# SyncE's store of a graph unit's raw rows, six steps behind its load in place of four

### Which function is being tuned?

```python
def reference(x, adj, gnn_W, gnn_b, Wr, br, ln_g, ln_b, W1, b1, W2, b2):
    # graph layer, on layernorm(x); degree d = adj.sum(-1)
    norm_adj = adj * d**-0.5 [:, :, None] * d**-0.5 [:, None, :]
    x = x + relu(norm_adj @ (layernorm(x) @ gnn_W.T + gnn_b))
    # experts, on layernorm(x)
    xt = layernorm(x).reshape(16384, 128)
    top_p, top_idx = top_k(softmax(xt @ Wr + br), 2)
    weights = top_p / top_p.sum(-1)
    y[e] = gelu((norm(xt) * ln_g[e] + ln_b[e]) @ W1[e] + b1[e]) @ W2[e] + b2[e]
    return x + sum(weights * y[top_idx])
```

### What does the change do?

SyncE's loop takes its store from a new stage constant, STORE = 6, in place of TURN = 4; the store of unit t-6 stands in step t, and the loop has two steps more at its end. The other engines use TURN as before.

```diff
-        STAT1, XD, GNN, SUM, STAT2, TURN, LOGITS, SCALED = 0, 1, 2, 3, 5, 4, 5, 7
+        STAT1, XD, GNN, SUM, STAT2, TURN, LOGITS, STORE, SCALED = 0, 1, 2, 3, 5, 4, 5, 6, 7
...
                 if t.active[0]:
                     u, m, r = t.unit(0)
                     ge(sp, x1_ok, u - RING_A + 1)
                     sp.dma_start(x_in[:, r], pick(x_u, u)).then_inc(x_ld[r], 16)
                     ge(sp, adjT_ps, u - RING_A + 1)
                     sp.dma_start(adj_in[:, r], pick(adj_u, u)).then_inc(adj_ld[r], 16)
-                if t.active[TURN]:
-                    u, m, r = t.unit(TURN)
+                if t.active[STORE]:
+                    u, m, r = t.unit(STORE)
                     ge(sp, x1_ok, u + 1)
                     sp.dma_start(pick(rows_u, u)[:, :, 0:D], x1[:, r]).then_inc(rows_st[r], 16)
...
-            steps(sp, RING_A, UNITS, TURN, step)
+            steps(sp, RING_A, UNITS, STORE, step)
```

### What does the profiler show before the change?

The page is one execution under the profiler, slowest core; times in us unless marked ns, Lnnn a source line. Parts: engine busy times, 40 slices in busy tenths (PEclk is TensorE's granted clock), DMA queues, the critical chain, the costliest instruction groups (busy, mean ns, idle before and its releaser), DMA issues.

```text
span 722.1 us, 24959 instructions
## 1 busy us (share of the span) xinstructions
PE 632.5 (88%) x9138; PEld 598.7 (83%) x9138; DVE 558.0 (77%) x1791; ACT 531.9 (74%) x950; POOL 488.2 (68%) x446
## 2 busy tenths in 40 slices
PE   3767777777756859999999999999999999999996
PEld 2666777767414649999999999999999999999996
DVE  6577777787899967777777777777777777777775
ACT  3978778778766837777777777777777777777773
POOL 8988777878840065777676766767677676777753
PEclk9999999999975579999999999999999999999999
DMA  4255546456509411111121111111111111112210
GB/s 153 78 142 149 160 132 174 131 146 191 188 1 12 5 39 38 47 49 46 45 50 47 48 44 46 46 44 50 45 47 45 49 45 45 50 47 49 35 18 1
DMA packets 55296, 50.13 MB, mean 69 GB/s; under 512 B 23824, under 2 KB 40358, under 8 KB 55190
## 3 DMA queue, kind: packets, MB, share of 16 engines
q1 hardware_dynamic: 44626, 29.63, 19.1%
q0 software_dynamic: 9920, 18.90, 11.3%
q10 hardware_dynamic: 644, 0.12, 0.1%
HBM read 31.57 MB, written 18.81 MB: 70 GB/s over the span
## 4 chain that ended last, share of the span: by engine, by line
PE 66%; issue 9%; DMA 8%; DVE 7%; POOL 6%; ACT 3%; SPq 1%; POOLq 0%; DVEq 0%; ACTq 0%
PE banks L834 59%; DMA x_in<-in_x 5%; PE banks L802 3%; POOL x L485 3%; PE banks L841 2%; DVE stats L912 2%; DMA w_f<-in_w 1%; POOL y L478 1%; PE banks L765 1%; DVE mv L918 1%; SPq L345 1%; DMA gnn_b_col<-in_gnn_b 1%; DVE r_slot L1061 1%; DMA adj_in<-in_adj 1%; DMA tile_row<-token_rows,list_i 1%
## 5 line engine op out<-in xcount | busy, mean ns | idle before, releaser
L1176 DVE TENSOR_TENSOR hid_l<-banks,hid_h 128x1024 f16<-128x1024 f32 x155 | 189.7, 1224 | 93.9 <-ACT banks L682 93.9
L834 PE MATMUL banks<-xh,wts 128*128 128x128 f16 x2480 | 235.2, 220 | 2.3 <-DVE xl L1142 2.3
L680 ACT ACTIVATE hid_h<-banks 128x1024 f16<-128x1024 f32 x155 | 158.6, 1023 | 104.6 <-PE banks L834 104.6
L834 PE MATMUL banks<-wts,hid_h 128*128 x2480 | 233.0, 219 | 0.0
L535 POOL DMA_INDIRECT out<-result,list_i x155 | 157.0, 1013 | 100.9 <-DVE result L1153 100.6
L834 PE MATMUL banks<-wts,hid_l 128*128 x1240 | 223.7, 219 | 0.0
L834 PE MATMUL banks<-xl,wts 128*128 128x128 f16 x1240 | 217.7, 220 | 0.0
L527 POOL DMA_INDIRECT tile_row<-token_rows,list_i x155 | 160.1, 1033 | 83.5 <-issue 83.5
L834 PEld LDWEIGHTS banks<-xh,wts 128*128 x2480 | 198.5, 98 | 2.8 <-DVE xl L1142 2.8
L834 PEld LDWEIGHTS banks<-wts,hid_h 128*128 128x128 f16 x2480 | 190.5, 98 | 1.8
L682 ACT ACTIVATE banks<-banks 128x1024 f32<-128x1024 f32 x155 | 156.2, 1008 | 5.0
(11 more groups left out here) (193 smaller groups left out, 892.4 us busy)
## 6 DMA issues: line engine op xcount, KB each, us to landing
x_in<-in_x SPq DMA_DIRECT2D x32, 256.0 KB, 3.1
adj_in<-in_adj SPq DMA_DIRECT2D x32, 256.0 KB, 3.5
token_rows<-x SPq DMA_DIRECT2D x32, 256.0 KB, 3.4
tile_row<-token_rows,list_i POOLq DMA_INDIRECT x155, 2.7
out<-result,list_i POOLq DMA_INDIRECT x155, 2.3
w_f<-in_w SPq DMA_DIRECT2D x2, 1024.0 KB, 7.3
token_rows<-scales SPq DMA_DIRECT2D x1, 256.0 KB, 26.7
gnn_w_in<-in_gnn_w ACTq DMA_DIRECT2D x1, 64.0 KB, 3.1
```

The lines of the kernel that those rows point to most:

```text
L680: act.activation(hid_h[:, u % 3], z, ACT.Gelu, scale=1.0 / WSCALE).then_inc(hh_ok, 1)
L834: last = pe.matmul(out, stationary, moving, start=start, stop=stop)
L1176: dve.tensor_tensor(hid_l[:, u % 3], z_u, hid_h[:, u % 3], ALU.subtract).then_inc(hl_ok, 1)
```

### What were the times without the change?

| | before |
|---|---|
| median of 3 runs | 723.51 us (723.02 to 723.52) |
| profiled execution, its own time | 723.87 us |
| its span in the trace | 722.1 us |
| busy share PE / DVE / ACT / POOL | 88% / 77% / 74% / 68% |
| mean granted TensorE clock | 0.951 |
| DMA moved | 50.13 MB, mean 69 GB/s |
| share of the chain that ended last | PE 66%, issue 9%, DMA 8%, DVE 7%, POOL 6%, ACT 3% |

### What happened to the run time?

The kernel now needs 2.3% less time.

| | before | after |
|---|---|---|
| median | 723.51 us (723.02 to 724.18, 4 runs) | 707.19 us (706.92 to 707.42, 4 runs) |
| ratio | | 0.9774, 95% interval 0.9757 to 0.9791 |
| span of the profiled execution | 722.1 us | 705.2 us |
| mean granted TensorE clock | 0.951 | 0.950 |
| wait of VectorE for `x_in` (L912), 85 to 160 us | 13.2 us in 11 turns | none |

The forecast was 703.5 us, range 698 to 710.

What follows compares the result with a forecast made beforehand. No engine saturated in the graph stage; a loop through SyncE's store and load bounds it at 5.25 us a unit. Pace 16 us plus weights 4 us make 20: 723.5 - 20 = 703.5 us, range 698 to 710.

Steps and rivals of the forecast that it cites:

- The store alone sets this.: Graph stage: SyncE's wait before the store delays each x load by one unit, about 4.5 us; the load's own wait does not.
- the prediction's loop of three units in place of two: Graph stage: with the store six back, the loop through SyncE spans three units, and the engines set the pace.
- The pace after it, 4.6 us a unit, worth 16 us.: Graph stage: a unit goes from 5.25 to about 4.6 us over some 25 units, giving 16 us.
- 4 us off the weights at the end of the stage.: End of graph stage: second weights' transfer, 8.63 us on the chain, is loaded two sums earlier, which takes off 4 us.
- Room on the DMA engines.: Graph stage: same bytes moved; a unit in 4.6 us asks for about 171 GB/s against 147, with room left.
- Stores six units old.: Graph stage: sums wait for stores six units old, which still have several units to land; no size given.
- The strongest way to the other side, 725.5 us.: Graph stage: engines hold pace at 5.25 us, extra early load delays first units by 2 us; chance of slower 0.02.

### Why was the prediction right, and where its parts were off?

**Main cause.** The loads of x leave earlier, because SyncE no longer waits for a younger unit's sum in order to store it before it issues the next load. With the store four steps behind its load, the load of each unit waited, by program order, for one sum more than its own slot needed, and VectorE stood still for the data 1.2 us in 11 of 14 units (13.2 us between 85 and 160 us). This closed a loop, from GpSimd's sum over SyncE's store and load and VectorE's statistics to the sum two units later, 10.5 us long. With the store six behind this wait is zero, a unit takes 4.65 us in place of 5.32 (second to 29th sum: 125.47 and 143.62 us, 27 units), and the kernel 707.19 us in place of 723.51. With the store five behind, where the load is released exactly as early but still goes out behind a store, it took 707.59 us: the earlier release is sufficient by itself. TensorE's granted clock is not the reason: before the change it was 0.86 from 74 to 86 and from 98 to 110 us, but 1.00 from 110 to 153 us, and there a unit still took 5.33 us (sums from 110.48 to 153.08).

**"The store alone sets this."** So the prediction put the slow pace down to SyncE's store, by its wait for the younger sum. Right as to the instruction, incomplete as to how. It counted only when the load is released. The store ahead of it also cost time of its own on the same loop: its issue held the load back 0.82 us after the sum against 0.18, and x took 3.1 us to land against 2.6. With the release left as late as before and only this taken away (the loads wait for one sum more, the store stands behind them), the kernel took 710.60 us, 12.7 us under the 723.27 us of the kernel before on the same chip (where that one spread from 719.88 to 726.98). The two effects do not add up (12.7 and 15.7, together about 16), because either is enough to bring the loop from 5.3 us a unit down to about the pace of the engines: the order takes 1.1 us off each turn of 10.5 us, which spans two units (4.7 us a unit, an estimate), and from its 16th sum on that kernel took 4.65 us a unit as well. A mechanism that accounts for the whole difference need not be the only one that would. What the earlier release adds is room, some 3.9 us between landing and use, as the prediction's loop of three units in place of two has it. In the kernel with the late release, which has no such room, one transfer of 5.12 us made VectorE wait 3.16 us at once, and TensorE's granted clock was 0.66 in the stretch of 5 us behind it.

**The pace after it, 4.6 us a unit, worth 16 us.** Right: 4.65 us, and 18.2 us by the 29th sum (174.16 to 155.98). The term came out 2.2 us too small, mostly because it counted some 25 units where 27 gained, 0.67 us each. The floor was read from one turn of the old trace that no load had held, 4.49 us, and from ScalarE's busy time of 4.26. In the new trace GpSimd's `y` (2.91 us) and sum (1.27 us), a wait for VectorE of 0.5 us and TensorE's transposes, for which ScalarE waits 0.6 us, stand within a few tenths of each other. The chain of waits runs between ScalarE and TensorE, 4.69 us a turn. With the transposes put ahead of the logits on TensorE the pace fell by 0.04 us only, since ScalarE then waits for VectorE.

**4 us off the weights at the end of the stage.** This is the step that failed: that the experts' weights, loaded two sums earlier, would shorten the end of the stage by 4 us. It was taken from a transfer of 8.63 us on the chain of waits, and ScalarE's wait for it, 4.1 us, did go. But with the weights' loads put back two steps and everything else kept, the kernel took 707.24 us, no more than without, though ScalarE's wait for them came back with 1.7 us. Two things happened instead. After the 29th sum the stage lost 1.9 us (11.3 us for the last three sums in place of 9.4), GpSimd waiting 1.4 us of it for `relu`; with TensorE's transposes put ahead of its logits these three sums took 9.4 us again. With the weights' loads put back the three sums took 11.4 us too, so the weights' earlier place is not the reason. The chain of waits runs between ScalarE and TensorE until 162.6 us, so the loop that now sets the pace may hold these sums as well; this was not isolated. And from the last sum to `onehot` the kernel gained 0.7 us (24.42 against 25.10 us), as the chain there now runs through VectorE's routing work:

```profile
179.43 0.60 DVE r_m L987
180.06 1.34 DVE mask L988
181.42 0.69 DVE wts L958
182.11 0.58 DVE mask L990
182.71 0.70 DVE r_i L991
183.43 0.69 DVE wts L958
```

These are six pieces of the changed kernel's chain (start us, us, what), all on VectorE and one right behind the other. VectorE had this work before too; ScalarE's wait for the weights ran beside it. The sum is 18.2 - 1.9 + 0.7 = 17.0 us by the traces (16.9 by the spans, 16.3 by the medians), where 16 + 4 = 20 was forecast. Against the forecast the pace brought 2.2 us more, the weights nothing in place of 4, and the last three sums took 1.9 back. That the total still came within 3.7 us of the forecast owes something to these errors going both ways: with the pace worth only the 16 us forecast, the time would have been about 709.4 us, just inside the range.

**Room on the DMA engines.** The prediction held that a unit in 4.6 us asks the DMA engines for about 171 GB/s, with room left. Right: from 85 to 140 us they moved 172 GB/s at a share of 0.55, in place of 143 at 0.50, and x landed sooner. The Trainium skill, "DMA: Bandwidth & Descriptors", section "Rules for kernel authors", says to issue a DMA early, compute, and wait for it late, so that its fixed cost overlaps. The trace agrees: 2.6 us of landing cost nothing once the load left a unit earlier.

**Stores six units old.** The prediction held that no sum would have to wait for the store that frees its slot. Right. GpSimd's waits in the stretch from 85 to 160 us have none for a store. The last store of `x1` was issued by 168.6 us, and the expert stage gathered its first rows at 236.6.

**The strongest way to the other side, 725.5 us.** It had the pace stay at 5.25 us a unit, because the engines hold each other, and the extra early load delay the first units by 2 us. It did not occur: the pace is 4.65 us, the first sums stand at 25.38 and 30.54 us before and 25.35 and 30.51 after, so the extra early load delayed nothing, and the fourth came 1.4 us sooner (42.22 to 40.82).

The Trainium skill, "Perfetto Trace Analysis", section "Optimization Strategy", says that the same gap repeated over a stretch, on the engine that should be saturated, can mean that there is not enough SBUF or PSUM for the next tile (buffer count, tile sizes). Here that reading would have misled: the ring of six was large enough, and VectorE's gap of 1.2 us a unit went with no buffer added. What cut the ring short was the place of a wait in an engine's program.

### What carries over to other kernels?

Where one engine issues both loads and stores, compare the count that the store waits for with the count that the next load needs. If the store's is larger, it holds the load back, and the ring is in effect shorter than it was made. Put the store back until both ask for the same event, and issue the load first. Here the first of the two gave nearly everything; issuing the load first added some tenths of a us at most (707.59 to 707.19 us). Done alone, with the release left late, it brought the kernel to 710.60 us. A transfer on the chain of waits is worth no more than the distance to the work that runs beside it: before a second term is added, look for what ends the same stretch on the other engines.

### What did the runs show of the hardware?

- A store of 256 KB issued just ahead of a load of 256 KB on the same engine made it leave 0.6 to 0.8 us later and take 0.3 to 0.5 us longer to land (medians 3.1 us before, 2.9 with the store five behind, 2.6 with the loads ahead).
- With the loads waiting for one sum more, a single load took up to 5.1 us where the median was 2.6 (50 to 150 us); no run here shows the reason. TensorE, which worked 2.38 of the 5 us from 61 to 66 us after it, had a granted clock of 0.66 in the next 5 us and of 1.00 in those before and behind.
- GpSimd took 2.91 us in the changed kernel for a power of 16 elements a partition and 1.27 us for an addition of 512: the small operation is the dearer one, and it is over 60% of the unit's 4.65 us.
